# A layer's sequences as one hardware loop in place of eight written-out copies

## The chip, the cores and the metric

The kernel runs on one core of a Trainium2 chip. The core has five engines with instruction streams of their own: TensorE (PE in the profile, its weight loads PEld), VectorE (DVE), ScalarE (ACT), GpSimd (POOL) and SyncE (SP, which only issues transfers here). They meet through semaphores: an instruction can add to one and can wait until one has reached a value. The metric is the device time of one execution in microseconds (us). Before the change it is 8662.32 us, the median of 3 runs (8657.74 to 8663.32).

## What is computed

The reference is a stack of four mixer and feed-forward pairs on an array of 8 sequences x 512 tokens x 128 channels. The change is in the second piece of the first pair ("L0_ffn", named L0f in the profile): a narrow-window attention transformer of 6 layers, 16 heads of 64, windows of 32 tokens. One layer, cut to what matters:

```python
h = shift_tokens(x)                       # half of the channels, one token later
q, k, v = split(h @ Wqkv, 3)              # 128 -> 3 * 1024
q, k = l2norm(q) * qs, l2norm(k) * ks     # by head
q, k = rotary(q), rotary(k)               # cos, sin and a scale by position
# each window of 32 tokens sees itself and the window before it
attn = softmax(where(mask, -max, q @ k.T * 8))
x = x + (attn @ v) @ Wo
h = (shift_tokens(x) - mean) / sqrt(var + 1e-5) * g + b
a, gate = split(h @ W1 + b1, 2)
x = x + (a * gelu(gate)) @ W2 + b2
```

The eight sequences of a layer are independent of each other. The six layers follow each other, since each reads what the one before wrote.

## The kernel before

The net is the function `narrow_attention_net`. It keeps the whole activation `f` (8 sequences of 4 tiles of 128 tokens) in SBUF. A sequence is worked on tile by tile, in an order that is one list of steps, `MAIN`: for each of four tiles the projections of a later tile, the transposes of the next one, the scores and softmax and values of this one in two groups, the output projection of the tile before, and one slice of the feed-forward of the sequence before. `MAIN` is PE's order. ACT, DVE and POOL get orders of their own from it (`in_order`, which sorts their events by an estimated time). The work is software-pipelined across sequences: `lag(step)` says whether a step in the body of sequence b belongs to b, to b - 1 (the end of its values and its feed-forward) or to b + 1 (its first projections), and `sequence(step, b)` gives the number, modulo 8.

Each engine's program is a function `body(e, it, b, l, last)` that emits all its steps for one sequence. `it` = 8 l + b counts sequences over layers, and every wait is for a semaphore value that is a multiple of `it` plus a constant. `b` is used for the address of the sequence in `f`. `last` is true for the eighth sequence of a layer: there the engines wait for the next layer's projection weights (`qkv_ready`) and DVE rebuilds the rotary table. `go_round(e, body)` calls `body`. Before the change it opens one hardware loop over the 6 layers (line 649) and writes `body` out eight times inside it, with b as a Python number.

All four computing engines share `go_round`. SP has a loop of its own (lines 700 to 720) with a hardware loop over six of the sequences. Weights come once a layer: w1, w2, b1, b2 and ln for the feed-forward are loaded in the first sequence's body, and every engine that needs them waits at the step `("end",)`, the last of a body; wqkv and the scales are loaded in the last body.

Two other nets of the kernel use loops whose shape is read further down. The second attention net (L1f, `local_attention_net`, 2 layers) has in its own `go_round` a hardware loop over layers (line 1437), in it one over seven sequences (line 1438), and then an eighth body. L1a (line 2519) has one loop over 8 steps, 7 of them passes of the loop.

Lines of the profile that the prediction names, all in L0f unless said: L1035 the mask matmuls that open a score group on PE, L1041 its score matmuls, L1049 the transposes of the probabilities, L1072 the value matmuls, L1015 projections, L1022 transposes of q and k, L1082 the output projection. DVE: L935 the row maxima of the scores, L937 their scaling, L947 the normalised probabilities, L981 the last add of the feed-forward, which writes a whole sequence of `f` and stands once in each body. ACT: L832 the exponentials, L848 the copy of the values' result out of PSUM.

Of the kernel before, what the change touches and what calls it, by code (L numbers as in the profile page):

```python
# [16 lines left out]
BATCH, SEQ = 8, 512  # L17
# [330 lines left out]
def narrow_attention_net(nc, g, name, heads, depth, w):  # L348
# [159 lines left out]
    with ExitStack() as ctx:  # L508
# [55 lines left out]
        def programs(r, STEPS):  # L564
# [79 lines left out]
            def go_round(e, body):  # L644

                if not main:
                    body(e, 0, -1 if STEPS is BEFORE else BATCH, None, True)
                    return
                with e.Fori(0, depth) as l:
                    for b in range(BATCH):  # L650
                        body(e, l * BATCH + b, b, l, b == BATCH - 1)

            block = r.block()

# [74 lines left out]
            def _(e):  # L729
# [8 lines left out]
                def body(e, it, b, l, last):  # L738
                    for step in POOL_STEPS:
# [36 lines left out]
                        elif kind == "rstd":  # L776
# [6 lines left out]
                            e.drain()  # L783
                            e.tensor_scalar(shifted[:], shifted[:], -1.0, None, ALU.mult).then_inc(rstd_ready.sem, 1)
                go_round(e, body)

            @block.scalar
            def _(e):
                def body(e, it, b, l, last):
                    for step in ACT_STEPS:  # L790
# [76 lines left out]
                        elif kind == "end":  # L867

                            e.wait_ge(feed_ready, (l + 1) * (16 * FEED_DMAS))
                            e.sem_inc(passed, 1)  # L870
                go_round(e, body)

            @block.vector
            def _(e):
# [3 lines left out]
                def body(e, it, b, l, last):  # L878
                    for step in DVE_STEPS:
# [103 lines left out]
                        elif kind == "end":  # L983

                            e.wait_ge(feed_ready, (l + 1) * (16 * FEED_DMAS))
                            e.sem_inc(passed, 1)
                go_round(e, body)

            @block.tensor
# [3024 lines left out]
```

## Time and profile before

| | |
|---|---|
| median of 3 runs | 8662.32 us (8657.74 to 8663.32) |
| profiled execution | 8662.32 us, span 8660.0 us |
| L0f's main part | from 700 us to 4833 us |
| busy over the span | PE 79%, DVE 65%, ACT 58%, POOL 48% |
| matmuls / weight loads | 92628 / 92628 |
| instruction queues | q8 712 packets, 11.67 MB; q14 352 packets, 2.88 MB |
| mean granted TensorE clock | 0.903 |

The profile has a line for the granted clock in 40 slices of the span, and it can be asked for any window. A released wait is put down to the instruction or transfer that came last. "issue" stands where an engine was idle and the profile shows nothing that it waited for. The instructions of an engine's sequencer (branches, register arithmetic, semaphores) are not counted as busy; the view of one source line shows them with their durations, as PEldq, DVEq and so on. COMPARE_BRANCH is the branch at the end of a hardware loop, and FUSED_REGOPS the register instruction at the head of the loop's body.

### The profile page before, as it was taken

How to read it: one execution, taken by the hardware profiler on the slowest of the kernel's cores; microseconds unless marked ns; L12 is line 12 of the kernel's file. 1: busy time of each engine (PE TensorE's matmuls, PEld its weight loads, DVE VectorE, ACT ScalarE, POOL GpSimd, SP SyncE). 2: the span in 40 equal slices, each digit the busy share in tenths (PEclk: the TensorE clock that was granted, in tenths of full speed). 3: DMA queues.
4: the chain of work that ended last, by engine and by line, in shares of the span. 5: the costliest groups of instructions: out<-in, count | busy, mean ns of one | idle time of the engine just before them, and what ended most of it. 6: DMA issues, size and time to landing. Idle time of an engine off the chain costs nothing. (4 is left out here: it accounts for less than half of the span.)

```text
span 8660.0 us, 250660 instructions
## 1 busy us (share of the span) xinstructions
PE 6875.4 (79%) x92628; PEld 4829.9 (56%) x92628; DVE 5654.8 (65%) x11929; ACT 4994.2 (58%) x10706; POOL 4199.1 (48%) x3732
## 2 busy tenths in 40 slices
PE   5767998998998998998899499997888767634267
PEld 2325666766666666666666377785555423223245
DVE  6885776776676676676677366665767678844432
ACT  4546776786776776777777344444767545402112
POOL 4555665665665665665566244444444345530000
PEclk8898999999999999999999699998989878866578
DMA  3321111111111111111111200000000133232001
GB/s 123 121 93 46 41 39 45 41 41 46 39 41 44 42 39 43 44 38 45 43 40 39 80 5 5 5 5 21 14 22 14 32 134 120 94 110 65 20 0 29
DMA packets 234136, 412.76 MB, mean 48 GB/s; under 512 B 41944, under 2 KB 125360, under 8 KB 214128
## 3 DMA queue, kind: packets, MB, share of 16 engines
q1 hardware_dynamic: 225344, 377.76, 13.8%
q8 instruction: 712, 11.67, 0.6%
q10 hardware_dynamic: 1584, 15.21, 0.4%
q0 software_dynamic: 6144, 5.25, 0.4%
q14 instruction: 352, 2.88, 0.1%
HBM read 208.61 MB, written 32.18 MB: 28 GB/s over the span
## 5 line engine op out<-in xcount | busy, mean ns | idle before, releaser
L1015 PE MATMUL L0f_ring<-L0f_wqkv,L0f_hT 128*128 128x512 f32 x2324 | 1185.0, 616 | 119.7 <-DMA L0f_scales<-L_ffn_scales_dram 81.7
L761 POOL TENSOR_TENSOR L0f_qr<-L0f_qs,L0f_table 128x512 f32<-128x512 f32 x776 | 989.6, 1275 | 414.2 <-ACT L0f_qs L802 290.6
L768 POOL TENSOR_TENSOR L0f_qr<-L0f_qr,L0f_m 128x512 f32<-128x512 f32 x776 | 985.6, 1270 | 296.1 <-issue 151.7
L832 ACT ACTIVATE L0f_scores<-L0f_scores,L0f_nmx,L0f_rn 128x64 f32<-128x64 f32 x3072 | 983.6, 398 | 121.9 <-DVE L0f_nmx L937 120.7
L1072 PEld LDWEIGHTS L0f_o<-L0f_pT,L0f_vmix 64*64 64x64 f32 x18480 | 766.6, 138 | 151.3 <-issue 128.9
L1072 PE MATMUL L0f_o<-L0f_pT,L0f_vmix 64*64 64x32 f32 x18480 | 809.3, 222 | 41.2 <-ACT L0f_pT L840 27.0
L1072 PE MATMUL L0f_o<-L0f_pT,L0f_vb 64*64 64x32 f32 x6160 | 756.5, 221 | 0.0
L775 POOL TENSOR_TENSOR L0f_qr<-L0f_qr,L0f_rn 128x512 f32<-128x512 f32 x388 | 396.6, 1043 | 677.9 <-DVE L0f_rn L929 676.3
L906 DVE TENSOR_TENSOR L0f_m<-L0f_ring,L0f_table 128x512 f32<-128x512 f32 x776 | 521.4, 685 | 213.2 <-ACT L0f_qs L802 207.4
L1072 PEld LDWEIGHTS L0f_o<-L0f_pT,L0f_vb 64*64 64x64 f32 x6160 | 609.6, 138 | 0.0
L802 ACT ACTIVATE L0f_qs<-L0f_ring 128x512 f32<-128x512 f32 x776 | 473.8, 611 | 221.9 <-PE L0f_ring L1015 215.1
L1015 PEld LDWEIGHTS L0f_ring<-L0f_wqkv,L0f_hT 128*128 128x128 f32 x2324 | 388.2, 193 | 368.1 <-issue 323.7
L914 DVE TENSOR_REDUCE L0f_ssq<-L0f_sq 128x8 f32<-128x512 f32 x776 | 509.6, 675 | 71.5 <-ACT L0f_sq L807 66.7
L1022 PE MATMUL L0f_ring<-const_ident,L0f_qr 128*128 128x128 f32 x3088 | 486.3, 280 | 60.9 <-DVE L0f_m L906 50.4
L1022 PEld LDWEIGHTS L0f_ring<-const_ident,L0f_qr 128*128 128x128 f32 x3088 | 354.8, 141 | 300.7 <-issue 250.7
L848 ACT ACTIVATE L0f_oT<-L0f_o 128x512 f32<-128x512 f32 x385 | 237.9, 618 | 492.8 <-PE L0f_o L1072 492.8
L807 ACT ACTIVATE L0f_sq<-L0f_qs 128x512 f32<-128x512 f32 x776 | 483.8, 644 | 3.6 <-DVE L0f_ssq L914 3.2
L1082 PEld LDWEIGHTS L0f_ring<-L0f_wo,L0f_oT 128*128 128x128 f32 x3088 | 389.8, 198 | 100.2 <-ACT L0f_oT L848 90.5
L2095 POOL TENSOR_TENSOR L2a_dbu<-L2a_du,L2a_bc_all 128x512 f32<-128x512 f32 x256 | 319.3, 1269 | 231.6 <-DVE L2a_da L2213 199.8
L2095 POOL TENSOR_TENSOR L0a_dbu<-L0a_du,L0a_bc_all 128x512 f32<-128x512 f32 x256 | 319.8, 1271 | 229.0 <-DVE L0a_da L2213 198.0
L943 DVE TENSOR_REDUCE L0f_sums<-L0f_scores 128x8 f32<-128x512 f32 x384 | 265.2, 691 | 204.3 <-ACT L0f_scores L832 189.0
L1082 PE MATMUL L0f_ring<-L0f_wo,L0f_oT 128*128 128x128 f32 x3088 | 389.9, 281 | 0.8 <-ACT L0f_oT L848 0.8
(538 smaller groups left out, 17230.9 us busy)
## 6 DMA issues: line engine op xcount, KB each, us to landing
L0f_vmix<-L0f_vb SPq DMA_DIRECT2D x768, 128.0 KB, 2.4
L0a_bc_all<-L0a_bc_rows SPq DMA_DIRECT2D x32, 2048.0 KB, 11.5
L2a_bc_all<-L2a_bc_rows SPq DMA_DIRECT2D x32, 2048.0 KB, 11.3
L0f_vmix<-L0f_vb SPq DMA_DIRECT2D x672, 64.0 KB, 2.0
L1f_vmix<-L1f_vb SPq DMA_DIRECT2D x96, 128.0 KB, 2.3
L0f_wqkv<-L_ffn_wqkv_dram SPq DMA_DIRECT2D x7, 1536.0 KB, 6.0
L2f_parts<-L2f_zero ACTq DMA_DIRECT2D x8, 1088.0 KB, 11.5
n_s<-mixer_out SPq DMA_DIRECT2D x32, 256.0 KB, 5.0
```

The lines of the kernel that those rows point to most:

```text
L761: e.tensor_tensor(rotated, qs[:, q % QN], spread(cos, 1, 8), ALU.mult).then_inc(cosed.sem, 1)
L768: e.tensor_tensor(rotated, rotated, m2[:, q % SN], ALU.add).then_inc(added.sem, 1)
L802: e.activation(qs[:, q % QN], ring.at(step)[:], ACT.Copy).then_inc(copied.sem, 1)
L807: e.activation(sq[:, q % SN], qs[:, q % QN], ACT.Square).then_inc(squared.sem, 1)
L832: a = e.activation(s_ps[:, s, h, j], s_ps[:, s, h, j], ACT.Exp, bias=nmx[:, s, col:col + 1], scale=rn[:, tt, 2 * u, col:col + 1])
L906: e.tensor_tensor(m2[:, q % SN].rearrange("p h (a d) -> p h a d", a=2), swapped, spread(sin, 1, 8).rearrange("p h (a d) -> p h a d", a=2), ...
L914: e.tensor_reduce(ssq[:, tt % 2, slot(step)], sq[:, q % SN], AX.X, ALU.add).then_inc(summed.sem, 1)
L1015: e.matmul(bank[:], hT[:, tt * P:tt * P + P], wqkv[:, col:col + 512], start=True, stop=True).then_inc(full, 1)
L1022: a = e.transpose(bank[:, j * P:j * P + P], qr[:, tt % 2, 2 * c + "qk".index(what), 2 * j:2 * j + 2, :], g.ident[:])
L1072: a = e.matmul(o_ps[half, j, cols], values, pT[half, s, j, cols], start=True, stop=True)
L1082: a = e.matmul(bank[:, 0:C], oT[:, tt % 2, j, :], wo[:, j, :], start=j == 0, stop=j == pairs - 1)
L2095: e.tensor_tensor(dbu[:, s], du[:, par, d], bc_all[:, n // QN, 0, n % QN], ALU.mult).then_inc(dbu_ready.sem, 1)
```

## The change

`go_round` keeps the loop over layers, but sequences 0 to 6 of a layer become one hardware loop around a single copy of `body`, with `b` a register; the eighth is written out behind it. All four computing engines change in the same way.

```diff
                 with e.Fori(0, depth) as l:
-                    for b in range(BATCH):
-                        body(e, l * BATCH + b, b, l, b == BATCH - 1)
+                    with e.Fori(0, BATCH - 1) as b:
+                        body(e, l * BATCH + b, b, l, False)
+                    body(e, l * BATCH + BATCH - 1, BATCH - 1, l, True)
```

The lines behind it move down by one (L1035 becomes L1036). The order of the steps within a body stays. PE's instructions before, where the first body ends (L1116 is the step `end`) and the second begins:

```order
L1047 REGISTER_ALU
L1049 MATMUL L0f_scores<-const_ident,L0f_prob 128x128 x4
L1116 REGISTER_ALU
L1030 ISA
L1030 REGISTER_ALU
L1032 ISA
L1035 MATMUL L0f_scores<-L0f_mask,ident_bf 128x256 x2
L1041 MATMUL L0f_scores<-L0f_kT,L0f_qT 32x64 x32
```

The same place now, at the end of the hardware loop's body:

```order
L1048 REGISTER_ALU
L1050 MATMUL L0f_scores<-const_ident,L0f_prob 128x128 x4
L1117 REGISTER_ALU
L650 REGISTER_ALU
L650 COMPARE_AND_BRANCH
L1031 ISA
L1031 REGISTER_ALU
L1033 ISA
L1036 MATMUL L0f_scores<-L0f_mask,ident_bf 128x256 x2
L1042 MATMUL L0f_scores<-L0f_kT,L0f_qT 32x64 x32
```

What stands behind L650 COMPARE_AND_BRANCH is the eighth body; six times of seven the branch goes back to the head of the loop instead. In all, PE has 5736 matmul instructions in a layer's code before (717 a body) and 1434 after. DVE, at the same place, now:

```order
L930 SCALAR_TENSOR_TENSOR L0f_rn<-L0f_est,L0f_rn 128x32
L986 ISA
L650 REGISTER_ALU
L650 COMPARE_AND_BRANCH
L935 ISA
L936 TENSOR_REDUCE L0f_mx<-L0f_scores 128x8
L938 SCALAR_TENSOR_TENSOR L0f_nmx<-L0f_mx,L0f_rn 128x8
L954 ISA
L955 TENSOR_TENSOR f<-L0f_ring,f 128x128
```

Its working instructions are the same ones; the register instruction ahead of L936 and those that make addresses in `f` (L954) stay.

## Rows read from the trace of the kernel before

**Rows 1.** The page's first part: busy us (share of the span) by engine.
```profile
PE 6875.4 (79%) x92628; PEld 4829.9 (56%) x92628; DVE 5654.8 (65%) x11929; ACT 4994.2 (58%) x10706; POOL 4199.1 (48%) x3732
```

**Rows 2.** Windows, one undisturbed sequence: us, busy (x) by engine, PEclk, DMA share, GB/s.
```profile
956.10:1037.90 81.80, 77.03 (x1320) 56.61 (x1319) 58.89 (x134) 64.25 (x148) 51.70 (x46) 1.00 0.14 39
```

**Rows 3.** Timeline, DVE, line 981: start us, us, engine, line, operation, out<-in.
```profile
874.67 0.93 DVE L981 TENSOR_TENSOR f<-L0f_y,f 128x512 f32<-128x512 f32 x1
...
1120.36 0.95 DVE L981 TENSOR_TENSOR f<-L0f_y,f 128x512 f32<-128x512 f32 x1
...
1201.71 0.96 DVE L981 TENSOR_TENSOR f<-L0f_y,f 128x512 f32<-128x512 f32 x1
...
1283.42 0.94 DVE L981 TENSOR_TENSOR f<-L0f_y,f 128x512 f32<-128x512 f32 x1
...
1380.90 0.95 DVE L981 TENSOR_TENSOR f<-L0f_y,f 128x512 f32<-128x512 f32 x1
...
1471.89 0.69 DVE L981 TENSOR_TENSOR f<-L0f_y,f 128x512 f32<-128x512 f32 x1
...
1561.00 0.96 DVE L981 TENSOR_TENSOR f<-L0f_y,f 128x512 f32<-128x512 f32 x1
...
4124.77 0.94 DVE L981 TENSOR_TENSOR f<-L0f_y,f 128x512 f32<-128x512 f32 x1
...
4215.88 0.69 DVE L981 TENSOR_TENSOR f<-L0f_y,f 128x512 f32<-128x512 f32 x1
```

**Rows 4.** Line 649 over the run: duration ns min/median/max, first and last start.
```profile
L649 PEldq COMPARE_BRANCH  x6: 83/3882/3979, 1381.4 to 4812.1; - x6
```

**Rows 5.** Timeline, PE, behind the first crossing; in brackets idle before and releaser.
```profile
1385.75 0.39 PE L1035 MATMUL L0f_scores<-L0f_mask,ident_bf 128*128 128x256 bf16 x2 [3.08 <-issue]
1386.07 0.32 PE L1041 MATMUL L0f_scores<-L0f_kT,L0f_qT 64*32 64x64 f32 x9
1388.48 1.10 PE L1041 MATMUL L0f_scores<-L0f_kT,L0f_qT 64*32 64x64 f32 x55 [2.10 <-issue]
```

**Rows 6.** Waits of PE in L0f, 700 to 4830: us in total, times, longest.
```profile
PE L0f_ring L1015 <- DMA L0f_scales<-L_ffn_scales_dram: 81.7, 6, 13.8
PE L0f_scores L1049 <- DVE L0f_prob L947: 68.6, 96, 1.2
...
PE L0f_scores L1035 <- issue: 14.5, 5, 3.1
PE L0f_scores L1041 <- issue: 10.8, 5, 2.4
```

**Rows 7.** Windows behind a crossing, and behind the wait for the feed-forward weights.
```profile
1387.40:1397.60 10.20, 9.12 (x134) 7.85 (x135) 1.32 (x5) 3.29 (x10) 2.04 (x2) 0.50 0.02 6
...
1476.10:1486.30 10.20, 8.12 (x137) 6.45 (x138) 2.71 (x12) 1.68 (x5) 2.04 (x2) 0.50 0.26 71
```

**Rows 8.** Lines 1438, 1437 (L1f) and 2519 (L1a) on PE's sequencer.
```profile
L1438 PEldq FUSED_REGOPS  x14: 127/128/138, 5927.7 to 6747.6; - x14
...
L1438 PEldq COMPARE_BRANCH  x14: 76/208/242, 5993.6 to 6805.1; - x14
...
L1437 PEldq COMPARE_BRANCH  x2: 74/1713/3352, 6396.8 to 6867.8; - x2
...
L2519 PEldq COMPARE_BRANCH  x7: 79/3612/3782, 5099.2 to 5783.6; - x7
```

**Rows 9.** Windows, one pass of L2519's loop and one of L1438's.
```profile
5099.20:5213.90 114.70, 103.28 (x2114) 91.32 (x2114) 75.31 (x109) 45.98 (x68) 52.74 (x33) 0.97 0.02 5
6050.30:6105.70 55.40, 47.57 (x488) 32.30 (x487) 40.25 (x107) 40.62 (x111) 26.74 (x26) 0.97 0.06 14
```

**Rows 10.** Timeline, PE, the wait for the feed-forward weights.
```profile
1478.18 0.60 PE L1035 MATMUL L0f_scores<-L0f_mask,ident_bf 128*128 128x256 bf16 x2 [4.91 <-DMA L0f_ln<-L_ffn_ln_dram]
```

**Rows 11.** Timeline, ACT and DVE, behind the first crossing.
```profile
1393.18 0.60 ACT L848 ACTIVATE L0f_oT<-L0f_o 128x512 f32<-128x512 f32 x1 [9.21 <-PE L0f_o L1072]
...
1391.13 0.69 DVE L935 TENSOR_REDUCE L0f_mx<-L0f_scores 128x8 f32<-128x512 f32 x1 [3.12 <-issue]
```

## The prediction, made blind

> **What bounds the kernel now.** I read the page's shares first. PE is the busiest engine over the whole span, 79%, but the span is a chain of stages and the change touches one of them, the first attention net (L0f, from 700 to 4833 us) [rows 1]. So I went to windows of one sequence inside it. In an undisturbed sequence of 81.8 us PE works 77.0 us, 94%, at a granted clock of 1.00; ACT works 64.3, DVE 58.9, POOL 51.7 [rows 2]. PE is the bound of this stage, with under 5 us of slack in a sequence. Anything that stops PE there lands on the time almost whole.
>
> The next view is one marker per sequence, DVE's last write of the feed-forward (L981). Six sequences of the first layer, between 874.67 and 1283.42 us, give five intervals with a mean of 81.75 us. The interval that crosses from the last sequence of one layer to the first of the next is 1471.89 - 1380.90 = 90.99 us, and in the fifth and last such crossing 4215.88 - 4124.77 = 91.11 us [rows 3]. A crossing thus costs 9.3 us more than a step inside a layer. What differs: inside a layer the eight bodies are written out one behind the other, and at a crossing every engine takes the backward branch of L649.
>
> The view of that line's instructions shows it. PE's COMPARE_BRANCH has six records: the last (not taken) is 83 ns, the median is 3882 ns and the longest 3979 ns [rows 4]. PE's timeline has two stops there: 3.08 us before L1035, then after nine matmuls of L1041 another 2.10 us, both put down to "issue", so no semaphore held it [rows 5]. Over the five crossings the two sum to 14.5 + 10.8 = 25.3 us, 5.06 each [rows 6]. Behind the stops comes a stretch of 10.2 us at granted clock 0.50, that is 1.2 GHz of 2.4 [rows 7].
>
> **What decides: does the shorter jump still stall?** The change puts sequences 0 to 6 of a layer into one hardware loop. PE then takes the branch of L650 6 times in each of 6 layers, 36 new taken branches, beside the 5 outer ones that stay. The jump is back over one body instead of eight. The trace has three more PE loops to read from. The inner loop of the second attention net (L1438), 488 matmuls an iteration, has branches of 208 ns median and 242 ns at most: no stall. Its outer loop (L1437) jumps over two such bodies, 2 x 488 = 976 matmuls, and its taken branch is 3352 ns. The loop of L1a (L2519), 2114 matmuls, has a median of 3612 ns [rows 8, 9]. One L0f body has 1320 matmuls [rows 2]. It lies beyond 976, which stalls, and below 2114, which stalls. So I take a stall at each of the 36, and the stalls seem not to grow with distance (3.35, 3.61, 3.88 us for 976, 2114 and eight times 1320 matmuls). Where between 488 and 976 the stall begins does not matter: 1320 is above both.
>
> The Trainium skill, "Runtime: NRT & Kernel Launch", section "Instruction fetch mechanics", says that instructions are fetched ahead in sequence, and that a taken branch to a target outside the buffered window waits for a fetch. By this rule, the trace agrees: 208 ns for the near jump and over 3 us for the far ones [rows 8].
>
> **The price of one jump.** From the crossing: 9.3 us, everything included [rows 3]. By parts: PE stops 5.06 us, and then pays for the half clock. What the half clock costs can be read by itself at another place. After the first sequence of each layer PE waits for the feed-forward weights (4.91 us at 1478.18) with no jump, and a stretch at 0.50 follows as well [rows 7, 10]. The interval over this place is 1561.00 - 1471.89 = 89.11 us [rows 3], 7.36 above 81.75; less the 4.91 us of wait, the clock costs 2.45 us. So by parts a jump is 5.06 + 2.45 = 7.5 us. The 1.8 us between the two is either recovery from PE's longer wait for the next layer's weights half a sequence earlier (81.7 us in 6 waits, the longest 13.8 [rows 6]), or really of the jump. The inner jumps have no such wait ahead of them, so I take the middle, 8.4 us, and keep 7.5 and 9.3 as ends.
>
> Is it PE's alone? DVE stalls at the crossing too: its L935 starts at 1391.13 after 3.12 us of "issue", while PE had written the scores at 1388.48 + 1.10 = 1389.58 [rows 5, 11]. ACT needs L935 and L937 behind it for its exponentials L832, but ACT's order has L848 ahead of them, which PE's L1072 releases only at 1393.18 [rows 11]. So DVE's stall is covered by PE's, and whether it stays at the shorter jump does not enter the sum. If the cover fails it costs 1391.13 - 1389.58 = 1.55 us a jump. POOL's and ACT's next work also hangs on what PE makes after its stop.
>
> **The other parts.** The first inner jump of each layer (6 of 36) comes directly behind the 4.91 us wait for the feed-forward weights, which already brings the clock down. There the half clock is mostly paid for: I count 5.06 + 0.8 = 5.9 us, where 0.8 is my share of the 2.45 for a longer stretch; the bounds are 5.1 and 9.3.
> Registers: semaphore targets and addresses now depend on two counters. By the order a body's register rows (ISA and REGISTER_ALU) go from 44.5 in the mean to 49 on PE, and from 44.4 to 52 on DVE. The dearest register instruction of a nested loop on PE takes 128 ns in the median [rows 8]. 4.5 x 0.128 x 42 bodies is 24 us if all of it lay on PE's path, and 0 if PE's sequencer is ahead of the array; with 5 us of idle in a sequence I take 4. DVE's, 7.6 rows, lie in its idle 23 us of a sequence [rows 2].
> What is removed: the straight code of sequences 1 to 6. It shows no stall to win. The fastest step inside a layer is 81.35 us (1120.36 to 1201.71) and the mean 81.75 [rows 3], so identical bodies could gain 0.4 us on some 30 steps, 12 us at most, or lose about as much if the slow placement is repeated. I take 0.
> SP's programme does not change. The 5 outer jumps stay at their price, and the last body is entered by a branch not taken (83 ns [rows 4]).
>
> **Sum.** 30 x 8.4 = 252; 6 x 5.9 = 35; registers 4; together 291 us. The profiled execution took 8662.32 us, 8660.0 of it span, and is itself the median of the three runs (8657.74 to 8663.32). 8662.3 + 291 = 8953, rounded to 8955 us, 3.4% slower.
>
> **Rivals.**
> A, the jump is cheap. The loop's body stays where the sequencer finds it, as at L1438: 36 x 0.2 us and 4 for registers, 11 us, less up to 12 from equal bodies: 8661 to 8673, no difference to be told (0.2% is 17 us, about what a measurement of this kernel can tell). Against it: the outer loop of two bodies, 976 matmuls, already stalls [rows 8, 9].
> The Trainium skill's "Advanced Engine Details and Errata", section "Control Flow Timing", gives a compare-and-branch as about 108 ns. By that figure alone 36 of them would be 4 us, an estimate from that page, and the change would be invisible. The trace has 76 to 242 ns only for branches that are near or not taken [rows 8].
> B, PE's stop is partly absorbed. PE waits in each sequence for DVE and ACT (L1049 on DVE's L947, 68.6 us in 96 waits [rows 6]); after a stop the others are ahead and these waits vanish, and the second stop of 2.10 us may go if the loop's head lies elsewhere in a fetched piece. Then a jump costs 3.08 + 2.45 = 5.5 us: 36 x 5.5 = 199, 8861 us. Against it: at 4.91 us of wait nothing was absorbed, and the head moves by a few instructions only.
> C, dearer jumps. Every one costs the crossing's 9.3 and DVE's stall of 1.55 comes out from its cover: 36 x 10.85 = 391, 9053 us. Against it: L848 stands ahead of L832 in ACT's order at every jump [rows 11].
> D, faster. If jumps of any length within this net stopped costing, because fewer different instructions are fetched, the 5 outer crossings would lose their 9.3 us (46 us) and equal bodies win 12: 8604 us. It decides only if PE holds two bodies, 2640 matmuls, at once; two of 488 were already too many [rows 8, 9].
>
> **How the numbers follow.** The forecast of a stall at each jump at 7.5 to 9.3 us: 0.80. B 0.08, C 0.05, A 0.05, D 0.02. Slower by over 0.2%: 0.80 + 0.08 + 0.05 = 0.93; within 0.2%: 0.05; faster: 0.02. The forecast's own ends are 30 x 7.5 + 6 x 5.1 = 256 (8918) and 36 x 9.3 + 24 = 359 (9021). The range reaches down half the way to B and up half the way to C: 8885 to 9030.
>
> **What would show it.** In the profile after, L650 should have 42 COMPARE_BRANCH records on PE with a median of 3.5 to 4.0 us, and L649 5 long ones as now. Each should be followed by an "issue" stop before L1036 of about 3 us and one in L1042 of about 2 us, some 41 of each, and by about 10 us at clock 0.50. L982 should step by 89 to 91 us in place of 81.75; its granted mean clock falls below 0.90. L1016 to L1083 keep their counts. Wrong it is if PE's branch at L650 takes about 0.2 us (A), if the second stop is missing or the step is under 88 (B), or if DVE's L936 releases what PE waits for next (C).

## The result: 3.15% slower, and the profile after

The changed kernel takes 8931.77 us in the median of 4 runs (8927.04 to 8942.20). The kernel before, on the same chip, takes 8660.16 us (8657.74 to 8663.32). The ratio is 1.0315, with a 95% interval of 1.0298 to 1.0333. The profiled execution took 8940.23 us, 8938.4 of it span, at a mean granted clock of 0.888 against 0.903. Against the profiled execution of before this is 277.9 us more. The prediction's sum was 291 us.

The page of the changed kernel: busy time by engine, the instruction queues (packets, MB, share of 16 DMA engines), and the score matmuls' group.

```profile
PE 6992.4 (78%) x92628; PEld 4914.0 (55%) x92628; DVE 5659.0 (63%) x11929; ACT 4985.7 (56%) x10706; POOL 4195.4 (47%) x3732
...
q8 instruction: 796, 13.04, 0.6%
...
q14 instruction: 163, 1.34, 0.0%
...
L1042 PE MATMUL L0f_scores<-L0f_kT,L0f_qT 64*32 64x64 f32 x24576 | 358.0, 234 | 79.2 <-issue 79.2
```

The counts of PE, DVE, ACT and POOL are those of [rows 1], so no work was added. PE is nevertheless busy for 6992.4 - 6875.4 = 117.0 us longer with the same matmuls, and it also waits more. PE's instruction queue q8 moved 796 packets (16.4 KB each in the mean) against 712, 84 more, with 36 new taken branches. The other instruction queue, q14, moved 163 against 352.

Line 650 on PE's sequencer answers to line 649 before [rows 4].

```profile
L650 PEldq FUSED_REGOPS  x42: 127/128/138, 702.3 to 4943.5; - x42
...
L650 PEldq COMPARE_BRANCH  x42: 83/3638/3972, 793.9 to 5031.0; - x42
...
L649 PEldq COMPARE_BRANCH  x6: 79/3615/3917, 1436.0 to 5129.7; - x6
```

So every taken branch stalls (the shortest of the 36 new ones is 3308 ns), the new ones as long as the old ones: medians 3638 and 3615 ns. PE's waits in L0f, 700 to 5200 us, answer to [rows 6].

```profile
PE L0f_scores L1036 <- issue: 155.1, 41, 9.7
PE L0f_ring L1016 <- DMA L0f_scales<-L_ffn_scales_dram: 81.3, 6, 13.8
PE L0f_scores L1042 <- issue: 79.2, 41, 2.6
PE L0f_scores L1050 <- DVE L0f_prob L948: 73.0, 97, 1.2
```

There are 41 stops of each kind, 36 new and 5 old. The first row needs care, since its longest stop is 9.7 us. It now also holds the wait for the feed-forward weights, which in the kernel before had a row of its own in the same view:

```profile
PE L0f_scores L1035 <- DMA L0f_ln<-L_ffn_ln_dram: 30.1, 6, 5.4
```

In the new loop this wait stands directly ahead of the first jump of a layer, and the trace puts both down as one. The stops together grew by (155.1 + 79.2) - (30.1 + 14.5 + 10.8) = 178.9 us, 4.97 for each of the 36 new jumps. How much longer PE was busy has to be read over L0f alone, since the 117.0 us of the whole span also hold what later stages gained. From the first marker of a sequence to the 48th (see below), before and after:

```profile
785.45:4811.61 4026.16, 3673.78 (x61947) 2695.38 (x61946) 2779.99 (x6335) 3029.05 (x6909) 2399.57 (x2116) 0.98 0.15 42
```

```profile
787.45:5129.17 4341.72, 3811.57 (x61947) 2797.92 (x61946) 2784.56 (x6335) 3022.71 (x6910) 2397.44 (x2116) 0.93 0.14 39
```

The same matmuls took 3811.57 - 3673.78 = 137.8 us longer, at a mean clock of 0.93 against 0.98. Stops and longer matmuls make 316.7 us.

PE's timeline at the first inner jump shows the two stops, and the windows behind it the clock (us; busy (x) of PE, PEld, DVE, ACT, POOL; PEclk; DMA share; GB/s).

```profile
888.45 0.39 PE L1036 MATMUL L0f_scores<-L0f_mask,ident_bf 128*128 128x256 bf16 x2 [3.05 <-issue]
888.77 0.32 PE L1042 MATMUL L0f_scores<-L0f_kT,L0f_qT 64*32 64x64 f32 x8
890.90 1.11 PE L1042 MATMUL L0f_scores<-L0f_kT,L0f_qT 64*32 64x64 f32 x56 [1.81 <-issue]
```

```profile
890.50:900.70 10.20, 9.80 (x138) 8.53 (x138) 1.05 (x3) 3.50 (x10) 2.04 (x2) 0.50 0.01 3
900.70:911.00 10.30, 8.09 (x98) 5.13 (x96) 7.34 (x19) 6.13 (x14) 4.51 (x7) 1.00 0.26 70
```

This is the picture of the old crossing [rows 5, 7] at a new place. In the first 10.20 us PE is busy for 9.80 at 0.50, that is 1.2 GHz of 2.4, while DVE is busy for 1.05 us of them and ACT for 3.50.

The marker of a sequence, DVE's last write of the feed-forward, is now L982 [rows 3].

```profile
883.74 0.84 DVE L982 TENSOR_TENSOR f<-L0f_y,f 128x512 f32 x1 [0.19 <-issue]
974.85 0.86 DVE L982 TENSOR_TENSOR f<-L0f_y,f 128x512 f32 x1 [0.19 <-issue]
1064.73 0.85 DVE L982 TENSOR_TENSOR f<-L0f_y,f 128x512 f32 x1 [0.19 <-issue]
1155.99 0.84 DVE L982 TENSOR_TENSOR f<-L0f_y,f 128x512 f32 x1 [0.19 <-issue]
```

The steps are 91.11, 89.88 and 91.26 us. From such markers over the whole net, 48 in each kernel, comes the table by which all runs below are read. Each figure is a mean over the layers. Of the eight steps of a layer, the first six hold an inner jump in the changed kernel; the first of them also holds the wait for the feed-forward weights. The seventh has no jump (97.29 us before, 98.36 after, with the long wait for the next layer's weights), and the eighth is the crossing. "L0f" is the time from the first marker to the 48th, L1a that net's own stage.

| us | first step | steps 2 to 6 | crossing | L0f | L1a | span |
|---|---|---|---|---|---|---|
| before | 89.28 | 81.72 | 91.05 | 4026.2 | 994.0 | 8660.0 |
| after | 96.80 | 90.59 | 90.63 | 4341.7 | 964.9 | 8938.4 |

L0f lost 315.5 us, which the 316.7 us of stops and longer matmuls account for. The rest of the programme, which the change does not touch, gained 37.1, of which L1a 29.1. That second part was not in the prediction.

### The profile page after: what moved, and what is told of

It reads as the page before. It is cut to its first block and busy times, and to the rows that moved or that the text cites. A ratio compares the mean times of both kernels' runs of the same rounds, so it can differ in the third digit from the quotient of the medians.

```text
span 8938.4 us, 251590 instructions
## 1 busy us (share of the span) xinstructions
PE 6992.4 (78%) x92628; PEld 4914.0 (55%) x92628; DVE 5659.0 (63%) x11929; ACT 4985.7 (56%) x10706; POOL 4195.4 (47%) x3732
## 5 line engine op out<-in xcount | busy, mean ns | idle before, releaser
L1016 PE MATMUL L0f_ring<-L0f_wqkv,L0f_hT 128*128 128x512 f32 x2324 | 1214.9, 630 | 119.3 <-DMA L0f_scales<-L_ffn_scales_dram 81.3
L1073 PEld LDWEIGHTS L0f_o<-L0f_pT,L0f_vmix 64*64 64x64 f32 x18480 | 812.4, 144 | 147.3 <-issue 127.8
L1073 PE MATMUL L0f_o<-L0f_pT,L0f_vmix 64*64 64x32 f32 x18480 | 853.9, 228 | 36.0 <-ACT L0f_pT L841 24.7
L1073 PE MATMUL L0f_o<-L0f_pT,L0f_vb 64*64 64x32 f32 x6160 | 794.8, 227 | 0.0
L1073 PEld LDWEIGHTS L0f_o<-L0f_pT,L0f_vb 64*64 64x64 f32 x6160 | 642.4, 145 | 0.0
L1083 PEld LDWEIGHTS L0f_ring<-L0f_wo,L0f_oT 128*128 128x128 f32 x3088 | 421.7, 212 | 116.6 <-ACT L0f_oT L849 91.6
L936 DVE TENSOR_REDUCE L0f_mx<-L0f_scores 128x8 f32<-128x512 f32 x384 | 264.7, 689 | 278.9 <-PE L0f_scores L1042 259.2
L1042 PE MATMUL L0f_scores<-L0f_kT,L0f_qT 64*32 64x64 f32 x24576 | 358.0, 234 | 79.2 <-issue 79.2
```

The source lines that it names most:

```text
L1016: e.matmul(bank[:], hT[:, tt * P:tt * P + P], wqkv[:, col:col + 512], start=True, stop=True).then_inc(full, 1)
L1073: a = e.matmul(o_ps[half, j, cols], values, pT[half, s, j, cols], start=True, stop=True)
L1083: a = e.matmul(bank[:, 0:C], oT[:, tt % 2, j, :], wo[:, j, :], start=j == 0, stop=j == pairs - 1)
```

## The experiments

The theory: a taken branch on PE over a body of this size costs two fetch stops and a stretch of half clock, whatever the other engines do. The first rivals to it: the loss comes from the other engines' loops (fetch or registers), or the crossing's price is not the jump's but that of the weights' wait ahead of it.

**1. PE alone, and the others alone.** `go_round` writes the eight bodies out for one choice of engines and loops for the others.

```diff
-            def go_round(e, body):
+            def go_round(e, body, straight=False):
...
+                    if straight:
+                        for b in range(BATCH):
+                            body(e, l * BATCH + b, b, l, b == BATCH - 1)
+                        return
```

PE written out, ACT, DVE and POOL in the loop:

> The changed kernel, but PE's eight bodies of a layer are written out again; ACT, DVE and POOL keep the inner loop. Theory 1 (the time is lost in PE's 36 taken backward branches of L650, which wait for the fetch of the loop's head): PE has no inner jump, the time is that of the kernel before, 8660 us, within 10. Theory 2 (what costs is the register work for two counters on all engines, or the loops of the other three): three engines of four keep it, so at least half of the 272 us stays, 8790 us or more.

Measured: 8707.33 us (8705.57 to 8711.53), ratio 1.0061 [1.0045 to 1.0078]; L0f +56.3 us, L1a 996.1 (as before), steps 2 to 6 83.33.

PE in the loop, the others written out:

> The kernel before, but PE alone has the inner loop over seven sequences; ACT, DVE and POOL have their eight bodies written out. Theory 1 (PE's jumps are all of it): the time of the changed kernel, 8932 us, within 15, and the steps of the marker in L0f 90 to 91 us. Theory 2 (registers and the other engines' loops): at most half of the 272 us, 8800 us or less.

Measured: 8926.13 us (8920.80 to 8935.86), ratio 1.0313 [1.0296 to 1.0330]; L0f +302.6 us, L1a 965.4, steps 2 to 6 90.34.

Without PE's loop the time lies between the two theories: 47 us above the 8660 of the first, and well under the 8790 of the second. With PE's loop alone it is within 6 us of the first. PE's loop alone makes 302.6 of the 315.5 us. It also makes the gain in L1a, which does not come with the other engines' loops. The other engines' loops alone cost 56.3 us, but beside PE's only 12.9 more. Where they cost it is seen in PE's waits over four steps without a jump, first in this experiment (PE written out, 962 to 1293 us), then in the kernel before (956 to 1283).

```profile
PE L0f_ring L1096 <- DVE f L959: 7.7, 4, 1.9
PE L0f_scores L1054 <- DVE L0f_prob L952: 6.2, 8, 1.2
```

```profile
PE L0f_scores L1049 <- DVE L0f_prob L947: 5.4, 8, 1.2
PE L0f_ring L1091 <- DVE f L954: 3.7, 4, 0.9
```

It is one wait per body, for DVE's add L959 (L954 before), and it grows from 0.9 to 1.9 us. DVE's timeline at the head of a body shows why, first looped, then written out.

```profile
970.02 0.69 DVE L940 TENSOR_REDUCE L0f_mx<-L0f_scores 128x8 f32<-128x512 f32 x1 [0.59 <-issue]
970.79 0.78 DVE L942 SCALAR_TENSOR_TENSOR L0f_nmx<-L0f_mx,L0f_rn 128x8 f32<-128x8 f32 x1
971.49 0.28 DVE L959 TENSOR_TENSOR f<-L0f_ring,f 128x128 f32 x1
```

```profile
963.24 0.69 DVE L935 TENSOR_REDUCE L0f_mx<-L0f_scores 128x8 f32<-128x512 f32 x1
964.01 0.33 DVE L937 SCALAR_TENSOR_TENSOR L0f_nmx<-L0f_mx,L0f_rn 128x8 f32<-128x8 f32 x1
964.27 0.28 DVE L954 TENSOR_TENSOR f<-L0f_ring,f 128x128 f32<-128x128 f32 x1
```

Behind the branch the row maxima start after 0.59 us of "issue", and the scaling takes 0.78 in place of 0.33 us, so the add that PE waits for comes 0.9 us later: 971.49 - 962.37 = 9.12 us behind the marker against 964.27 - 956.07 = 8.20.

**2. DVE alone in the loop.** The same switch.

> The kernel before, but DVE alone has the inner loop over seven sequences. With PE straight and the other three looped, L0f was 56 us above the kernel before, 1.3 us a step. Theory (DVE's branch, its head register instruction of 160 ns and the register work for the address of f stand between its L935 and L954, and PE's L1091 waits for L954): DVE alone gives at least 45 of the 56 us. Rival (ACT's or POOL's loop, or PE's order): DVE alone gives under 25 us.

Measured: 8697.04 us (8692.99 to 8707.37), ratio 1.0049 [1.0033 to 1.0066]; L0f +47.3, steps 2 to 6 83.08. So 47.3 of the 56.3 us are DVE's. PE's busy time over L0f explains more than half of it: 3701.05 us against 3673.78, 27.3 us more, since behind some of the longer waits the clock falls to 0.50 for a few us.

DVE's own jump does not stall here. The record of its branch does not tell, as it is short (50 to 74 ns) with a stall too; what tells is when the instruction behind it starts. At the old crossing of the kernel before:

```profile
L649 DVEq COMPARE_BRANCH  x1: 74/74/74, 1388.0 to 1388.0; - x1
L649 DVEq FUSED_REGOPS  x1: 81/81/81, 1391.0 to 1391.0; - x1
```

And at an inner jump of the changed kernel:

```profile
L650 DVEq COMPARE_BRANCH  x1: 67/67/67, 890.9 to 890.9; - x1
L650 DVEq FUSED_REGOPS  x1: 160/160/160, 891.2 to 891.2; - x1
```

The first takes 3.0 us to come back, the second 0.3. What costs is the loop's head: the branch, FUSED_REGOPS of 160 ns, and addresses that now come from registers, in a chain PE waits for.

**3. The jump's parts: where the head lies.** Forty semaphore instructions for PE ahead of L0f's loops shift the loop in the instruction stream and change nothing else.

```diff
+                if main:
+                    for _ in range(40):
+                        e.sem_inc(passed, 1)
                 go_round(e, body)
```

> The changed kernel with 40 semaphore instructions on PE ahead of L0f's loops, run once (some 2 us). They only move the loop's head in PE's code. Theory 1 with placement (the second stop, 1.9 us in L1042 some 23 instructions behind the head, is the wait for the next fetched piece, because the head lies close to a piece's end): with the head moved over that end the second stop is gone at all 41 jumps, a jump costs about 3.1 us of stop plus at most 2.5 of half clock: the sum over L0f goes from 315 us above the kernel before to between 130 and 240. L1a's placement moves too, by an amount I can't tell. Theory without placement (two stops belong to any jump, whatever its place): L0f stays at 315, within 10.

Measured: 8853.30 us (8840.60 to 8871.12), ratio 1.0234 [1.0216 to 1.0251], 78.5 us less than the changed kernel; L0f +211.9 instead of +315.5. PE's waits in L0f and its timeline at the first jump:

```profile
PE L0f_scores L1036 <- issue: 160.7, 42, 11.2
PE L0f_ring L1016 <- DMA L0f_scales<-L_ffn_scales_dram: 81.2, 6, 13.7
PE L0f_scores L1050 <- DVE L0f_prob L948: 73.9, 96, 1.2
```

```profile
891.58 0.39 PE L1036 MATMUL L0f_scores<-L0f_mask,ident_bf 128*128 128x256 bf16 x2 [3.04 <-issue]
891.90 0.86 PE L1042 MATMUL L0f_scores<-L0f_kT,L0f_qT 64*32 64x64 f32 x64
```

The second stop is gone at every jump: 64 score matmuls run in one piece, and the row of 79.2 us has no counterpart. The first stop stays. In L0f 103.6 us went for 79.2 us of stop, since the clock fell less too: from the first to the 48th marker PE is busy for 3780.44 us against 3811.57, 31.1 less. The second stop therefore belongs to the place of the loop's head in PE's instructions, and not to the jump as such. That it is the wait for one more fetched piece fits the queue: q8 moved 755 packets against 796, 41 fewer, as many as there are jumps.

This run also shows the clock's price by itself. In 8 of the 30 steps 2 to 6 the clock did not fall behind the jump, in 14 it was at 0.50 for 10.2 us. Two neighbours (us; busy (x) of PE, PEld, DVE, ACT, POOL; PEclk; DMA share; GB/s):

```profile
1064.19:1149.08 84.89, 77.26 (x1319) 56.61 (x1318) 59.35 (x135) 64.42 (x149) 51.12 (x45) 1.00 0.14 38
1149.08:1237.95 88.87, 81.64 (x1319) 60.16 (x1318) 59.52 (x135) 64.37 (x149) 51.04 (x45) 0.94 0.13 36
```

The 8 steps are 84.81 us in the mean, 3.1 above the 81.72 of before, little more than PE's stop (2.7 in their mean). The 14 are 89.10. So a jump without the fall of the clock costs its stop, and the fall costs 4.3 us.

**4. Fewer jumps.** Two bodies in the loop, three passes, then the last two bodies: 12 taken inner branches instead of 36.

```diff
-                    for b in range(BATCH):
+                    with e.Fori(0, BATCH // 2 - 1) as j:
+                        for k in range(2):
+                            body(e, l * BATCH + j * 2 + k, j * 2 + k, l, False)
+                    for b in (BATCH - 2, BATCH - 1):
```

> The changed kernel with two bodies in the inner loop: three passes of two sequences, then sequences 6 and 7 written out. PE takes 2 inner jumps a layer instead of 6, over twice the distance. Theory 1 (a price per taken jump, whatever the distance beyond the stall's threshold): L0f 12 x 8.8 = 105 us above the kernel before. Theory 2 (a price per body that runs with two counters): all but little of the 315 us stays, 250 or more. If the price grew with distance, L0f would be over 150.

Measured: 8744.99 us (8744.15 to 8749.84), ratio 1.0107 [1.0090 to 1.0124]; L0f +121.1 us. The markers:

```profile
968.72 0.84 DVE L984 TENSOR_TENSOR f<-L0f_y,f 128x512 f32 x1 [0.19 <-issue]
1050.59 0.69 DVE L984 TENSOR_TENSOR f<-L0f_y,f 128x512 f32 x1
1140.75 0.85 DVE L984 TENSOR_TENSOR f<-L0f_y,f 128x512 f32 x1 [0.19 <-issue]
1222.63 0.69 DVE L984 TENSOR_TENSOR f<-L0f_y,f 128x512 f32 x1
```

The steps here are 81.87, 90.16 and 81.88. A step without a jump takes what it took before, although its addresses come from registers here as well; a step with one costs some 8.8 us more in the mean of the twelve (90.91 and 90.34 against 81.40 and 82.19 at the same places in a layer). That is 106 of the 121.1 us; most of the rest lies in the first and seventh steps. DVE's jump stalls here (at the first, 3.1 us from its branch to the next instruction), and the price is the same as in the changed kernel, where it does not: PE's stop covers it, as the prediction said.

**5. No jump at all.** The loop over layers is written out too, 48 bodies on all four engines.

```diff
-                with e.Fori(0, depth) as l:
+                for l in range(depth):
```

> The opposite of the change: L0f without any hardware loop, 48 bodies written out on PE, ACT, DVE and POOL, semaphore targets constants. Theory 1 (a taken far jump costs 9 us, straight code nothing): the 5 crossings fall from 91.05 to 81.8, L0f 46 us under the kernel before, 4 to 8 more from register instructions that are gone on DVE's path. L1a's placement moves and may take up to 30 us off or leave it. Together 8575 to 8615. Rival (the 9.3 us of a crossing are the pipeline's recovery from the wait for the next layer's weights, not the jump): the crossings stay at 88 us or more, 8640 or more.

Measured: 8588.71 us (8574.69 to 8603.86), ratio 0.9921 [0.9904 to 0.9938]: faster than both kernels. The last marker of the first layer and the first of the second:

```profile
1384.27 0.69 DVE L981 TENSOR_TENSOR f<-L0f_y,f 128x512 f32<-128x512 f32 x1
1466.10 0.69 DVE L981 TENSOR_TENSOR f<-L0f_y,f 128x512 f32<-128x512 f32 x1
```

The crossing takes 81.83 us (mean of five 81.77, before 91.05), although PE's long wait ahead of it is still there, as long as in [rows 6], only put down to "issue":

```profile
PE L0f_ring L1015 <- issue: 82.5, 6, 13.9
```

With it falls the reading that part of the crossing's 9.3 us was recovery from that wait: the whole of it was the jump. L0f gained 34.4 us: 46.4 at the crossings, less 12.0 at the other steps, 6.7 of them at the seventh. The 4 to 8 us expected from fewer register instructions did not come. L1a gained 29.5.

**6. L1a's gain by itself.** Twelve semaphore instructions for PE directly ahead of L1a's loop, in the kernel before.

```diff
+                for _ in range(12):
+                    e.sem_inc(passed_pe, 1)
                 steps(e, front, back)
```

> The kernel before, with 12 semaphore instructions (0.6 us) on PE ahead of the code of L1a, a later net that the change doesn't touch. Theory (L1a got 29 us faster in the changed kernel because its loop's head, L2519, came to lie elsewhere in PE's code: before, PE stops 5.05 us behind each of its 6 jumps in one piece, since the fetched piece ends 4 instructions behind the head; after, 2.15): the head now lies at the start of the next piece, the stop falls to 2.2 us, L1a takes 964 to 970 us instead of 994, the kernel 8625 to 8635 us. Rival (L1a gained from something else of the change, such as ACT's, DVE's and POOL's shorter code or the state it was entered in): L1a stays at 994, the kernel at 8655.

Measured: 8634.72 us (8628.76 to 8641.75), ratio 0.9971 [0.9960 to 0.9983]; L0f 4026.1 (as before), L1a 970.2, 23.8 less. In L1a PE's stop behind the branch is 5.35 us in the kernel before, 2.14 in the changed one and 1.82 here (first line: before, second: after, third: this experiment).

```profile
5106.41 3.57 PE L2783 MATMUL L1a_ring<-L1a_xc,L1a_wq 128*128 128x128 f32 x16 [5.35 <-issue]
```

```profile
5420.67 2.02 PE L2784 MATMUL L1a_ring<-L1a_xc,L1a_wq 128*128 128x128 f32 x16 [2.14 <-issue]
```

```profile
5106.46 2.02 PE L2783 MATMUL L1a_ring<-L1a_xc,L1a_wq 128*128 128x128 f32 x16 [1.82 <-issue]
```

The 16 matmuls behind it take 3.57 us in the first, where the granted clock is 0.50 over them, and 2.02 in the others, where it is 1.00. The branch itself did not change (L2519: median 3612 ns [rows 8]; 3564 in the changed kernel, where it is L2520). Twelve instructions that do nothing thus win most of what the change won in L1a. So that gain is, for the most part, one of placement and not of shorter code.

**7. A smaller body.** How small must a body be for PE to keep it? Most of the value matmuls of the changed kernel are left out.

```diff
-                            for j in range(GP):
-                                for i in range(NB):
+                            for j in range(1):
+                                for i in range(1):
```

> The changed kernel without most of the attention's value matmuls (L1073: 2 of 32 a group stay; the output is not the reference's). A body has some 820 matmuls in the trace in place of 1320, so the inner loop is shorter than the 976 that still stalled at L1437 and longer than the 488 that did not. Only PE's branch of L650 is read. If what counts is a fixed amount of code that PE holds, as the skill's page on the runtime says for TensorE (2048 instructions; this body is about 1800, that of L1437 about 2330), the 36 branches take 0.2 us each. If the limit lies lower, they stay at 3.4 us or more.

Measured in one run: 8671.09 us. Line 650 on PE's sequencer, and a window over one step:

```profile
L650 PEldq COMPARE_BRANCH  x42: 83/3540/4312, 785.8 to 4770.2; - x42
...
884.00:964.00 80.00, 65.05 (x819) 41.40 (x818) 58.75 (x133) 61.63 (x139) 51.17 (x45) 0.93 0.15 40
```

With 819 matmuls a pass it stalls nearly as long as with 1320. The body size from which PE stalls lies above the 488 of L1438, whose branch takes 0.2 us, and at or below 819. The Trainium skill, "Runtime: NRT & Kernel Launch", section "Instruction fetch mechanics", gives TensorE's instruction memory as 2048 instructions. This body has some 1,790 records in the trace, weight loads and sequencer's instructions included, so if a backward branch could reach all of that memory, it would not have stalled; the measured 3540 ns says that it can't. What the same section says of a taken branch that leaves the window, that it waits for a fetch, agrees with the traces here: 0.2 us at the near jump, 3.3 us or more at the far ones.

**8. Idle time without a jump.** To price the clock by itself, PE of the kernel before idles at the head of each body but the first, with 100 semaphore instructions in the one run and 34 in the other.

```diff
                 def body(e, it, b, l, last):
+                    if main and b:
+                        for _ in range(100):
+                            e.sem_inc(passed, 1)
```

> The kernel before (no inner loop), with 100 semaphore instructions of 51 ns on PE ahead of each body but the first of a layer: PE's array is kept idle some 5 us at the place where the jump stops it in the changed kernel, without a jump. Theory (a jump costs its stop plus what the half clock behind it takes, nothing of its own): the steps rise from 81.7 to 88.5 to 90.7 us, with stretches of about 10 us at clock 0.50 behind each. Rival (the jump itself has a further price, in the fetches behind it or in the other engines): they rise to 87 us or less.

Measured in one run: 9366.47 us. The instructions started some 150 ns apart, three times what had been counted on, so the idle time came to 14.4 us and not 5.

> As the run with 100 semaphore instructions, which held PE 14.4 us and not 5, since one takes 147 ns there: now 34 of them, 5.0 us of idle ahead of 42 bodies, in the kernel before, without a jump. The longer stop cost 17.5 us a step, 3.1 us beside the idle, with 20.5 us at clock 0.50 behind it. Theory (a jump is its stop plus the half clock): steps of 88.5 to 90 us, that is 5.0 of idle and 2.5 to 3.5 of clock. Rival (the jump has a price of its own, 1 us or more): steps of 87.5 or less, as the wait for the feed-forward weights does it (7.5 for 4.9 of idle), or a clock that doesn't fall.

Measured in one run: 8954.67 us. PE's waits, first with 100 instructions (880 to 1400 us), then with 34 (880 to 1350):

```profile
PE L0f_scores L1038 <- issue: 72.2, 5, 14.7
```

```profile
PE L0f_scores L1038 <- issue: 25.2, 6, 4.4
```

With 72.2 / 5 = 14.4 us of idle the steps 2 to 6 are 99.28 us, 17.6 above the 81.72 of before, 3.1 more than the idle. With 25.2 / 6 = 4.2 us they are 89.10, 7.4 above, 3.2 more than the idle. (The expectation had 5.0 us of idle here; it came out at 4.2, and the sum is made with the measured one.) These 3.1 and 3.2 us are not the whole price of the clock, since part of the idle comes back as shorter waits elsewhere in the step: PE is busy for 4.0 us longer in either run (81.02 and 80.99 us a step against 77.04), and its other waits shrink by 0.9 and 0.8. An idle of 4.2 us with no branch thus lowers the clock as a jump does: a stretch of about 10.2 us at 1.2 GHz in either case, and matmuls that take 4.0 us longer against 4.2.

## Why the prediction held, and where it missed

Forecast 8955 us, range 8885 to 9030, chance of slower 0.93; measured 8931.77. Step by step:

**PE is the bound, and every jump lands on the time.** Shown: with PE's loop alone L0f grows by 302.6 us of 315.5.

**The shorter jump still stalls.** Shown: 42 records of a median 3638 ns. The argument from the 976 matmuls of L1437 [rows 8, 9] to the 1320 of this body was enough, and rival A falls; experiment 7 shows that even 819 would stall. The Trainium skill, "Advanced Engine Details and Errata", section "Control Flow Timing", has about 108 ns for a compare-and-branch. On PE that lies between the 83 ns of a branch not taken and the 208 ns of the near one in L1438, and far below these.

**The price of one jump, 8.4 us: too small.** Measured: steps 2 to 6 grew by 90.59 - 81.72 = 8.87. By parts, for these 30 steps (PE's stops, its busy time and the rest of its idle time, each in the mean of a step):

| part | predicted | measured |
|---|---|---|
| stops of PE | 5.06 | 4.82 |
| half clock | 2.45 | 4.17 (PE busy for 81.21 against 77.04) |
| PE's other waits | nothing | -0.1 |
| not assigned | 0.9, between 0 and 1.8 | nothing |

The term that was mis-sized is the half clock: 2.45 us in the prediction, 4.17 here and 4.3 in experiment 3. It was read at the weights' wait as 7.36 - 4.91 = 2.45, on the assumption that nothing of the wait is absorbed, which the prediction also set against rival B. In that very step (1471.89 to 1561.00) PE is busy for 80.20 us, 3.2 above the 77.03 of [rows 2], so some 0.7 us of the wait was absorbed and hidden in the difference. The stretch at 0.50 also begins there at 1476.10 [rows 7], 2.1 us before PE works again at 1478.18 [rows 10], and costs nothing so long. The 1.8 us between the parts and the crossing were therefore clock and not recovery from the long wait, as experiment 5 shows: with the jump gone and the wait kept, the crossing falls from 91.05 to 81.77, by all of its 9.3 us. Of the two ends, 7.5 and 9.3, the upper one was the nearer.

**The first jump of a layer, 5.9 us: too small.** It was 96.80 - 89.28 = 7.5. The row of L1036 with its longest stop of 9.7 us shows that wait and fetch came one behind the other and did not overlap. Here the stops grew from 5.02 to 10.91 us, by 5.9 where the working had 5.06; PE's matmuls took 1.1 us longer where it had a share of 0.8, and the rest, 0.6, are other waits. So this term failed by its stops, and its share of the clock was about right.

**Registers 4 us, DVE's at nothing: the working failed.** DVE's idle time in a sequence is 23 us, but not where the loop's head is. There DVE's chain from the maxima to the add releases PE. Alone DVE's loop costs 47.3 us (experiment 2), 1.1 a body, where the prediction had nothing (its bound of 24 us was for PE's registers). Beside PE's loop it is 12.9 for three engines, which is why the miss stayed small. That the rows lie in idle time was read from a sum over a sequence, where it needed the wait that follows the head.

**DVE's stall covered.** It does not arise at the inner jumps: the instruction behind DVE's branch starts 0.3 us later and not 3 (experiment 2). Rival C's condition did not come about. Where it does arise, in experiment 4, it is covered.

**Equal bodies at 0, outer jumps at their price.** The crossing stayed at 90.63 against 91.05. Steps without a jump in experiment 4 are 81.87 to 81.91 in the mean, against 81.72.

**Missing from the sum: -37 us in later stages.** The change moved the code of L1a, and its jumps lost most of a fetch stop (30.3 us in 6 stops before, 12.9 after). No term of the sum and no rival held this, though the second stop of [rows 5] was named in rival B as something that could go with the head's place. It is the same kind of effect in another net.

The sum put right: 30 x 8.87 = 266, 6 x 7.5 = 45, the other steps and the crossings 4, later stages -37: 278 us, against 277.9 by the profiled executions. The forecast's 291 came near because two errors stood against each other, L0f 24.5 us too low and the stages behind it 37.1 too high. The mechanism was right; the nearness of the number is partly luck.

**Rivals.** B priced a jump at 5.5 us by two steps, absorption and a missing second stop. In the changed kernel only 0.1 us a jump was absorbed, with PE's loop alone 0.7. The second stop can go (experiment 3), and then a jump costs 5.9 us in the mean (211.9 / 36), near B's price but reached with the clock falling at only some of the jumps. D, no jump costs any more, did not come about by a loop, but its gain at the crossings is real where the jumps themselves are taken out (experiment 5: 46.4 us).

**What stays open.** Where between 488 and 819 matmuls PE begins to stall. Why the clock falls behind some of the stops in experiment 3 and not behind others of like length. Why in experiment 5 the steps without a crossing lost 12 us. And route_net, a later stage, took 497.7 us before and 492.1 after. In the experiments it took either 491 to 494 (the other engines or DVE alone looped, the forty instructions, the pairs, no loop, the smaller body) or 498 to 499 (PE alone looped, the padding ahead of L1a, the idle time); no run was made to settle what decides it.

## What to carry to other kernels

On the engine that sets the time, each pass of a hardware loop whose branch stalls costs several us: here 8.9, and 6 with the head in a better place. Look in the trace for loops that stall and loops that don't, and compare sizes, before rolling code up or writing it out; here writing it out entirely was the better direction. Price a stop of the bounding engine with what follows it as well, since some 5 us of stop cost 8.9. A price read as a difference of two steps can hide what was absorbed; compare the engine's busy time as well. And when code is moved, look at the jumps of every later stage: their stops depend on where their heads fall, by up to 3 us a jump.

## What the runs showed of the hardware

- The same branch costs one stop or two by the place of the loop's head alone: 40 instructions ahead of L0f's loop took away 79.2 us of stops, 12 ahead of L1a's shortened its 6 stops from 30.3 to 13.5 us in all.
- An idle of PE of 4.2 us brings about 10.2 us at 1.2 GHz and costs 3.2 us beyond itself; one of 14.4 us costs 3.1, although the trace shows 20.5 us at 0.50 there. Those begin while PE is still idle (a window from 900 to 905 us has no matmul and a clock of 0.50), where a low clock costs nothing. In both, PE's matmuls take 4.0 us longer.
- The stall of a taken branch stands in PE's record of the branch (3638 ns), but not in DVE's: there the record is 74 ns, and the next instruction starts 3.0 us later.
- Semaphore instructions in a row on PE started some 150 ns apart, although each has a record of 51 ns.
